# Gaps between SBUF buffers that change the byte offsets of matmul operands in a four-layer graph network

**Trace summary.** How to read it: one execution, slowest core, us unless ns; L and a number is a source line. 1 busy time by engine, 2 the same in 40 slices (tenths; PEclk the granted TensorE clock), 3 DMA queues, 4 the chain that set the end, 5 groups by cost and what they waited for, 6 DMA issues and landing times.

```text
span 1281.7 us, 29343 instructions
## 1 busy us (share of the span) xinstructions
PE 1242.1 (97%) x10473; PEld 1232.3 (96%) x10473; DVE 1032.5 (81%) x2469; ACT 893.9 (70%) x2027; POOL 413.7 (32%) x714
## 2 busy tenths in 40 slices
PE   4799999999999999999999999999999999999996
PEld 3699999999999999999999999999999999999996
DVE  6888888768888888888887888888887888877864
ACT  4677777666767777686676767677677776776664
POOL 1342332422342323425223342333324233333310
PEclk8899999999999999999999999999999999999999
DMA  4000010000000000001000000000000001000001
GB/s 148 18 26 5 14 35 9 26 18 18 34 18 16 16 33 16 16 16 32 17 16 16 33 16 16 16 33 16 16 33 16 16 16 33 25 1 18 34 2 35
DMA packets 27141, 30.09 MB, mean 23 GB/s; under 512 B 3280, under 2 KB 22224, under 8 KB 27088
## 3 DMA queue, kind: packets, MB, share of 16 engines
q1 hardware_dynamic: 27088, 29.37, 7.1%
HBM read 12.59 MB, written 8.39 MB: 16 GB/s over the span
## 4 chain that ended last, share of the span: by engine, by line
PE 92%; DVE 4%; ACT 2%; issue 1%; DMA 1%; POOL 0%; SPq 0%; ACTq 0%; DVEq 0%; POOLq 0%
PE gates L345 21%; PE relation L345 19%; PE aggregate L345 17%; PE gates L521 7%; PE aggregate L550 7%; PE attention L345 7%; PE aggregate L364 4%; PE aggregate L557 3%; PE gates L528 3%; PE relation L364 2%; PE attention L364 1%; PE attention L423 1%; DMA arow<-in_L_gnn_a_dram 0%; DVE hv L1388 0%; ACT X L850 0%
## 5 line engine op out<-in xcount | busy, mean ns | idle before, releaser
L345 PE MATMUL gates<-aT_hi,w_hi 128*128 128x256 f32 x768 | 218.3, 284 | 0.2
L345 PE MATMUL gates<-aT_lo,w_hi 128*128 128x256 f32 x768 | 214.4, 279 | 0.0
L345 PE MATMUL gates<-aT_hi,w_lo 128*128 128x256 f32 x768 | 214.4, 279 | 0.0
L1627 POOL TENSOR_TENSOR ln<-mv,minus_one 128x2 f32<-128x2 f32 x128 | 43.1, 337 | 431.5 <-DVE mv L1231 431.5
L345 PEld LDWEIGHTS gates<-aT_hi,w_hi 128*128 128x128 f32 x768 | 144.4, 188 | 1.6 <-issue 1.0
L345 PEld LDWEIGHTS gates<-aT_lo,w_hi 128*128 128x128 f32 x768 | 144.5, 188 | 0.0
L345 PEld LDWEIGHTS gates<-aT_hi,w_lo 128*128 128x128 f32 x768 | 144.3, 188 | 0.0
L928 ACT ACTIVATE tr<-gates,br 128x256 f32<-128x256 f32 x192 | 81.1, 479 | 75.8 <-PE gates L345 75.8
L850 ACT ACTIVATE X<-Y,ln 128x256 f32<-128x256 f32 x128 | 69.9, 597 | 59.3 <-POOL ln L1632 59.0
L345 PE MATMUL aggregate<-aT_hi,w_hi 128*128 128x256 f32 x384 | 109.9, 286 | 0.0
L1618 POOL TENSOR_TENSOR hN_lo<-XH,hN_hi 128x512 fp32r<-128x512 f32 x32 | 45.6, 1424 | 191.6 <-ACT hN_hi L779 191.6
(11 more groups left out here) (197 smaller groups left out, 4626.6 us busy)
## 6 DMA issues: line engine op xcount, KB each, us to landing
X<-in_x_dram SPq DMA_DIRECT2D x32, 256.0 KB, 2.9
XR<-XH SPq DMA_DIRECT2D x32, 256.0 KB, 2.3
out_dram<-YO SPq DMA_DIRECT2D x32, 256.0 KB, 2.8
tz<-in_L_gnn_w_w_dram SPq DMA_DIRECT2D x1, 512.0 KB, 6.8
tr<-in_L_gnn_w_w_dram SPq DMA_DIRECT2D x1, 512.0 KB, 7.6
rh<-in_L_gnn_w_w_dram SPq DMA_DIRECT2D x1, 512.0 KB, 7.6
hv<-in_L_gnn_W_dram SPq DMA_DIRECT2D x1, 256.0 KB, 2.8
arow<-in_L_gnn_a_dram SPq DMA_DIRECT2D x2, 128.0 KB, 4.3
```

The costliest lines, as they stand in the source:

```text
L345: mm = pe.matmul(o, l, r, start=start and j == 0, stop=stop and j == len(terms) - 1, skip_group_check=True)
L1627: pool.tensor_tensor(small[:, 2, :], means[:, :, 0], minus_one[:, :], ALU.mult).then_inc(ready, 1)
```

**Old kernel.**

| | before |
|---|---|
| time, median of 3 runs | 1282.88 us (1282.83 to 1283.16) |
| the profiled execution: its own time | 1283.48 us |
| the profiled execution: span of the profile | 1281.7 us |
| instructions in the profile | 29343 |
| DVE busy | 1032.5 us (81%) |
| ACT busy | 893.9 us (70%) |
| POOL busy | 413.7 us (32%) |
| bytes moved by DMA | 30.09 MB |

**Computes.**

```python
# _lin(v, W, b) = v @ W.T + b
# layer 0: attention
h = x @ W
e = leaky_relu(s1[:, :, None] + s2[:, None, :]) * adj        # s1 = h @ a1, s2 = h @ a2
y = elu(softmax(e) @ h + beta * h)
# layer 1: relation
q, k, v = x @ Wq.T, x @ Wk.T, x @ Wv.T
rel = adj.T * (q @ k.T)
y = (rel / norm(rel, axis=2)) @ v
# layer 2: convolution
y = norm_adj @ (x @ weight) + bias
# layer 3: three gated steps, h starts as x
for _ in range(3):
    a_in = a_out = adj @ h
    av = concat([a_in, a_out])
    z = sigmoid(_lin(av, w3, b3) + _lin(h, u3, bu3))
    r = sigmoid(_lin(av, w4, b4) + _lin(h, u3, bu3))
    hv = tanh(_lin(av, w5, b5) + _lin(r * h, u5, bu5))
    h = (1 - z) * h + z * hv
# after each layer: x = layernorm(x + y)
```

**Patch.**

`split` and `both_split` take a gap, and put an unused tensor of 8 x gap fp32 elements (32 x gap bytes of each partition) in front of a pair of operand halves. Every later buffer moves up by it. Buffers sized by a multiple of 256 bytes keep the offset mod 256 of their neighbour; small ones shift it.

```diff
-        def split(name, shape):
+        def split(name, shape, gap=0):
+            if gap:
+                sb(name + "_gap", [P, 8 * gap])
             return sb(name + "_hi", shape, F32R), sb(name + "_lo", shape, F32R)
-        def both_split(name, shape):
-            return [split(f"{name}{b}", shape) for b in range(BG)]
+        def both_split(name, shape, *gaps):
+            return [split(f"{name}{b}", shape, gaps[b]) for b in range(BG)]
...
-        adjT = split("adjT", [P, NT, N])
+        adjT = split("adjT", [P, NT, N], 6)
-        w0 = split("w0", [P, DT, D])
+        w0 = split("w0", [P, DT, D], 6)
-        gqk = split("gqk", [P, DT, D])
-        wv = split("wv", [P, DT, D])
+        gqk = split("gqk", [P, DT, D], 4)
+        wv = split("wv", [P, DT, D], 4)
         w2 = split("w2", [P, DT, D])
-        u3 = split("u3", [P, DT, D])
-        w4 = split("w4", [P, DT, D])
-        w34 = split("w34", [P, DT, D])
-        w5 = split("w5", [P, DT, D])
-        u5 = split("u5", [P, DT, D])
+        u3 = split("u3", [P, DT, D], 1)
+        w4 = split("w4", [P, DT, D], 5)
+        w34 = split("w34", [P, DT, D], 7)
+        w5 = split("w5", [P, DT, D], 7)
+        u5 = split("u5", [P, DT, D], 7)
...
-        xs = both_split("xs", [P, NT, D])
-        pt = both_split("pt", [P, NT, N])
+        xs = both_split("xs", [P, NT, D], 2, 5)
+        pt = both_split("pt", [P, NT, N], 5, 6)
...
-        xT = both_split("xT", [P, DT, N])
-        yT = both_split("yT", [P, DT, N])
-        hs = both_split("hs", [P, NT, D])
+        xT = both_split("xT", [P, DT, N], 2, 6)
+        yT = both_split("yT", [P, DT, N], 4, 1)
+        hs = both_split("hs", [P, NT, D], 1, 3)
...
-        hN = both_split("hN", [P, NT, D])
+        hN = both_split("hN", [P, NT, D], 7, 6)
-        hTs = both_split("hTs", [P, DT, N])
-        aT = both_split("aT", [P, DT, N])
+        hTs = both_split("hTs", [P, DT, N], 4, 4)
+        aT = both_split("aT", [P, DT, N], 4, 4)
...
-        rhs = both_split("rhs", [P, DT, N])
+        rhs = both_split("rhs", [P, DT, N], 4, 4)
```

**Estimate beforehand.** TensorE, busy for 97% of the span, was taken as the bound. Terms of 2.5 us less, 1.4 us more and 1.2 us less made 2.3 us less, 1280.5 us, with a range of 1273 to 1286 us.

**Outcome.** The edit hardly moved the run time (+0.4%).

| | before | after |
|---|---|---|
| time, median of 5 runs each | 1282.88 us (1281.19 to 1284.55) | 1288.13 us (1287.95 to 1289.36) |
| ratio after / before | | 1.004, 95% interval 1.003 to 1.0051 |
| span of the profile | 1281.7 us | 1286.1 us |
| matmuls in 1,180 us, from 70 to 1250 us | 10020 | 9985 |

A forecast was written before the change was run, and what follows sets the result against it.

The forecast's parts named there:

- TensorE bounds the span: Whole kernel: TensorE is busy for 97% of the span, so only the interval between matmul starts can give or take time.
- A difference of zero is slow: Products whose weights and moving operand start at the same offset mod 256: 118.3 to 120.0 ns a matmul, gates 116.7.
- Zero is the only bad difference: All matmul products: only zero was priced as slow; a possibly faster new difference was left to the range's low end.
- w4, w34 and the first graph's w5 were given no term: Gate matmuls moved to new nonzero differences: nothing added or taken in the sum of 2.3 us less.
- u3 and u5 were given a gain: 3,072 matmuls of adjT with hN, u3 and u5: half the way from 117.5 to 116.7 ns, 1.2 us less.
- w5 and the second aT come to zero: Gate product w5 with the second aT: 576 matmuls at 2.5 ns each, 1.4 us more.
- Three pairs off zero: pt and xs, hs and yT, yT and xT: 384 matmuls times 3.3 ns and 768 times 1.6 ns, 2.5 us less.
- The way to the slower side that the prediction named: 3,456 matmuls of w4, w34, w5 from 116.7 to 118.3 ns, 5.5 us more, near 1286 us; slower by over 0.2%: 0.18.
- The sum itself: Whole kernel: the terms together make 2.3 us less, given as 1280.5 us.

**Why the prediction was wrong: one bad difference was assumed, and the gates stood on a good one.**

The main cause: the time of a matmul depends on the byte offset of its moving operand less that of its weights, mod 256, and the change moved most of the gated layer off a good difference. In the kernel before, all 5,760 matmuls of that layer (w4, w34 and w5 with aT, u3 with hTs, u5 with rhs; 55% of all) had the moving operand 32 bytes ahead of the weights, and started about 117 ns apart inside a product. The change gave all but the second graph's u5 other differences. One of these, 192 bytes, was as good (116.6 ns); at the others they took 117.8 to 119.7 ns. In sum the layer took 6.7 us more, and the kernel went from 1282.88 to 1288.13 us. Those differences alone, put into the kernel before, gave 1288.46 us against 1282.98. The changed kernel with only this layer's differences put back took 1282.28 us, and the kernel before beside it 1283.49 us: the same within the noise. With every buffer moved by 160 bytes and all differences kept, the time was 1283.55 us, the same too.

Point by point:

- TensorE bounds the span, so only the interval between matmul starts counts. Held. In the steady state the profile shows no idle time and a granted clock of 1.00 before and after, and there are 2555 or 2556 matmuls in 300 us where there were 2565.
- A difference of zero is slow. Held. With only the gated weights moved to a difference of zero the kernel took 1293.29 us (one run), 9.8 us more.
- Zero is the only bad difference: any other costs the gates nothing, and takes u3, u5 and adjT with hN half the way to 116.7 ns. This is the step that failed. It was read from a trace in which only four differences occur (0, 32, 160 and 224 bytes), while the change brings in 64, 96, 128 and 192. With only the gated weights moved so that the difference is 96 bytes the kernel took 1295.0 us (one run), as bad as zero.
- w4, w34 and the first graph's w5 were given no term, as if any difference but zero were equal. They took 3.2 us more (0.4, 1.9 and 0.9).
- u3 and u5 were given a gain, together with adjT with hN 1.2 us less. u3 and u5 took 2.1 us more. Their 117.5 ns was the interval of adjT with hN; inside their own products the trace before has 116.8 to 117.2 ns, so they had nothing to gain. adjT with hN took 0.8 us less, but only 0.1 us less in the kernel with the gated layer put back, where its offsets are the same as after the change; so a gain from its new difference is not shown.
- w5 and the second aT come to zero, 1.4 us more. It was 1.4 us, and 1.4 us again with the gated layer's differences alone.
- Three pairs off zero, 2.5 us less. In the trace they took 0.4 us less, and in kernels that left them at zero they took between 0.6 us less and 0.8 us more than before, so the gain was mis-sized and may be nothing. None of them came to 32 bytes. The first graph's pt with xs went from 119.7 to 118.0 ns inside the product at 64 bytes; the second graph's came to 96 bytes and stayed where it was, 119.3 and 119.5 ns.
- The way to the slower side that the prediction named, that the gates' new differences are worse than the old, with 5.5 us for w4, w34 and w5, is what happened: those three took 4.6 us more. Its end near 1286 us counted the gain of the three pairs in full and left out u3 and u5. It should have been the likeliest case. The gates' interval was the lowest of the products compared and they are a third of the matmuls, so of a move to differences that nobody had measured more was to be lost than won.
- The sum itself: 2.3 us less than 1282.88 is 1280.6 us, not 1280.5. That changes nothing.

The Trainium skill says under "Back-to-back issue gap" of "TensorE: Matmul & The Clock Gate" that the isolated gap between matmuls is N / 2.4 + 2.5 ns when warm, which by an estimate is 109.2 ns for 256 columns. The traces show 116.6 to 120.0 ns, for a stream in which each matmul has its own weight load. Under "Step-by-step: what each phase is for" the same page says that two independent read ports feed the streaming operand and the weight load, and that loading the next weights takes no read bandwidth from the running matmul. If the two reads were independent in every way, moving the weight buffers alone should have changed nothing. By 32 bytes it made the kernel 0.8% slower and by 192 bytes 0.9%, with every instruction the same. Which read is held up, or whether either is, no run shows.

What stays open is the mechanism. The runs show that the relative offset of the two operands changes the pace, not that two reads collide, nor why 96 bytes costs as much as 0 while 32 costs little. The difference is also not all. From the changed kernel to the one with the gated layer put back, the other products kept their offsets, and yet w0 with the first pt went from 114.6 to 117.4 ns inside the product, and adjT with the first hN from 115.3 to 117.8. What moves them was not tried.

**What to carry to other kernels.**

- Where TensorE has no idle time, divide a stretch at full clock by its matmuls. That number (117.0 ns here) went up to 118.3 in the slowest kernel, with nothing but the layout of the buffers changed. Look at the long intervals too, as the overlap of the matmuls hides short waits: if they have not grown and the clock is the same, the cause is in the matmuls themselves.
- Before operands are moved, list the relative offset of weights and moving operand of each product with its share of the matmuls. Leave a product that is at the lowest interval seen where it is, and try a new difference on one large product before it is given to all.
- A price list from one layout holds only for the differences that occur in it.

**What the runs showed of the hardware that had not been expected.**

Intervals inside the gated products between 75 and 1250 us, at the full granted clock; each is the mean over all products of one pair, without the first and last interval of each product (which is where waits fall):

| moving operand less weights, bytes mod 256 | ns per matmul of 256 columns | from |
|---|---|---|
| 0 | 118.9 to 119.9 | gated weights moved by 32 bytes; after, w5 with the second aT |
| 32 | 116.6 to 117.2 | before; after, u5 with the second rhs |
| 64 | 117.8 | after, w4 with the first aT |
| 96 | 119.5 to 120.0 | gated weights moved by 192 bytes; after, w34 with the first aT, u3 with the second hTs |
| 128 | 118.7 | after, w5 with the first aT |
| 160 | 118.2 | after, u5 with the first rhs |
| 192 | 116.6 | after, w4 with the second aT |
| 224 | 118.2 to 118.5 | after, u3 with the first hTs, w34 with the second aT |

The period is 256 bytes as far as the runs tell, with the layout worked out as above. With the gated layer put back, four of the five weight matrices stand 288 bytes from their moving operand mod 512, where before all stood at 32, and their intervals are 116.8 to 117.3 ns. A period of 128 does not fit: 32 and 160 bytes, or 64 and 192, differ by 1 ns or more.

At half clock the cost is not seen. In the kernel before, pt with xs of the first graph (a difference of zero) ran once early on at the lower of the two clock levels (1.2 GHz). By windows, and on the timeline of PE:

```profile
23.00:26.00 3.00, 2.68 (x12) 2.71 (x13) 2.61 (x6) 1.87 (x6) 0.00 (x0) 0.50 0.00 0
```

```profile
24.09 0.41 PE L345 MATMUL attention<-pt_hi,xs_hi 128*128 128x256 f32 x1
24.31 0.41 PE L345 MATMUL attention<-pt_lo,xs_hi 128*128 128x256 f32 x1
24.52 0.41 PE L345 MATMUL attention<-pt_hi,xs_lo 128*128 128x256 f32 x1
```

The starts are 0.21 to 0.22 us apart, 213.4 ns by the mean of ten intervals of the product. In the changed kernel the same product ran at the same granted clock with a difference of 64 bytes, and its ten intervals have the same mean, 213.4 ns; at full clock it took 119.7 ns at zero and 118.0 ns at 64 bytes. One product in each of two kernels is a small sample. 213.4 ns is 256 columns at one per clock of 1.2 GHz with nothing added; at 2.4 GHz that would be 106.7 ns, by the same estimate. The Trainium skill has N / 1.2 ns for the lower level, under "Back-to-back issue gap" of "TensorE: Matmul & The Clock Gate", and the 213.4 ns agree with it.
